# Every second load of adj issued by ScalarE instead of SyncE

### Which function is being tuned?

```python
def reference(x, adj, L0_gnn_h):        # x, h: 8192 x 128; adj: 8192 x 8192; all float32
    y = 0.9 * (adj @ x) + 0.1 * L0_gnn_h
    return _layernorm(x + y, axis=-1)   # (v - mean) / sqrt(var + 1e-5)
```

### What was edited?

The adj loads with odd numbers (25 of 51) are issued by ScalarE, on its own DMA queue; SyncE skips these and issues all else in the order of before. ScalarE issues the loads that need no place to be freed before anything else it does. Any other it issues ahead of its work on load number `RAW_NEEDS + 1`, after a wait for the same count of `rest_ready` that SyncE waited for.

```diff
+BY_ACT = [load for n, load in enumerate(load for load in LOADS if load[0] == "adj") if n % 2]
...
+ACT_ISSUES = {i: [load for load in BY_ACT if (RAW_NEEDS[load] and RAW_NEEDS[load] + 1) == i] for i in range(len(LOADS))}
...
+        def source_of(load):
+            what, n = load
+            if what == "own":
+                return x_own[:, own_columns(n)]
+            if what == "late":
+                return x_late[:, late_columns(n)]
+            return adj[ENDS[n] - P * columns(n):ENDS[n]].rearrange("(p w) -> p w", p=P)
+
         @block.sync
         def _(sp):
             for load in LOADS:
-                what, n = load
+                if load in BY_ACT:
+                    continue
                 if load in RAW_NEEDS and RAW_NEEDS[load]:
                     sp.wait_ge(rest_ready, RAW_NEEDS[load])
...
-                sp.dma_start(raw_of(load), source).then_inc(landed[load], 16)
+                sp.dma_start(raw_of(load), source_of(load)).then_inc(landed[load], 16)
...
+            for load in ACT_ISSUES[0]:
+                act.dma_start(raw_of(load), source_of(load)).then_inc(landed[load], 16)
+
             act.wait_ge(eps_ready, 1)
             nc.scalar.activation(unused_root[:, :], eps_quarter[:, :], ACT.Sqrt)
             for load in LOADS:
+                for issued in ACT_ISSUES[AT[load]]:
+                    if RAW_NEEDS[issued]:
+                        act.wait_ge(rest_ready, RAW_NEEDS[issued])
+                        act.dma_start(raw_of(issued), source_of(issued)).then_inc(landed[issued], 16)
                 what, i = load
```

### What does the profiler show before the change?

The page is one execution under the profiler, slowest core; times in us unless marked ns, Lnnn a source line. Parts: engine busy times, 40 slices in busy tenths (PEclk is TensorE's granted clock), DMA queues, the critical chain, the costliest instruction groups (busy, mean ns, idle before and its releaser), DMA issues.

```text
span 131.8 us, 1381 instructions; the slowest of 8 cores (128.9 to 131.8 us)
## 1 busy us (share of the span) xinstructions
PE 103.3 (78%) x488; PEld 82.6 (63%) x488; DVE 88.7 (67%) x84; ACT 76.5 (58%) x70; POOL 10.8 (8%) x26
## 2 busy tenths in 40 slices
PE   0009799759393999999658959999999989999960
PEld 0007477447262788766535737888866779889960
DVE  0027295559073999867676959868677869789762
ACT  4133755290509578663566766586666776678731
POOL 3000000000000000000000000000000002953700
PEclk9999999995999599999999999999999999999999
DMA  2999999999999999999999999999999999997121
GB/s 74 150 291 318 385 317 339 333 332 339 325 352 316 305 350 337 313 352 350 308 333 347 330 336 344 307 327 335 318 323 326 320 330 305 310 311 235 64 77 40
DMA packets 9366, 38.88 MB, mean 295 GB/s; under 512 B 1040, under 2 KB 1936, under 8 KB 7184
## 3 DMA queue, kind: packets, MB, share of 16 engines
q1 hardware_dynamic: 9360, 38.80, 90.5%
HBM read 38.27 MB, written 0.52 MB: 294 GB/s over the span
## 4 chain that ended last, share of the span: by engine, by line
DMA 56%; PE 17%; ACT 11%; DVE 9%; issue 2%; SPq 2%; DVEq 0%; ACTq 0%
DMA raw<-adj 56%; PE acc L532 10%; ACT head L378 9%; DVE rest L476 7%; PE tail L532 6%; SPq L267 2%; PE rows L583 1%; ACT late_head L378 1%; DVE residual L397 1%; DVE late_rest L476 1%; ACT normed L389 0%; DVE centered L495 0%; DVE stats L424 0%; PE rows L574 0%; PE rows_low L574 0%
## 5 line engine op out<-in xcount | busy, mean ns | idle before, releaser
L476 DVE TENSOR_TENSOR rest<-raw,head 128x1024 fp32r<-128x1024 f32 (+4 forms) x51 | 77.6, 1547 | 31.3 <-ACT head L378 26.3
L378 ACT CAST head<-raw 128x1024 fp32r<-128x1024 f32 (+4 forms) x51 | 66.2, 1309 | 43.2 <-DMA raw<-adj 29.1
L532 PE MATMUL acc<-head 128*128 128x512 f32 x56 | 17.2, 430 | 12.0 <-ACT head L378 12.0
L532 PEld LDWEIGHTS acc<-head 128*128 128x128 f32 x56 | 10.5, 202 | 17.6 <-ACT head L378 15.9
L532 PE MATMUL acc<-head,rest 128*128 128x512 f32 x56 | 18.5, 414 | 0.0
L532 PE MATMUL acc<-rest,head 128*128 128x512 f32 x56 | 18.2, 408 | 0.0
L532 PE MATMUL acc<-head,own_head 128*128 128x512 f32 x16 | 7.1, 535 | 11.0 <-ACT head L378 10.9
L532 PE MATMUL tail<-head,late_head 128*128 128x256 f32 x52 | 13.9, 296 | 1.0 <-ACT head L378 1.0
L532 PE MATMUL tail<-head,late_rest 128*128 128x256 f32 x52 | 13.2, 282 | 0.0
L532 PEld LDWEIGHTS acc<-rest,head 128*128 128x128 f32 x56 | 11.2, 201 | 2.6
L532 PEld LDWEIGHTS acc<-head,rest 128*128 128x128 f32 x56 | 11.1, 199 | 2.6
(11 more groups left out here) (65 smaller groups left out, 66.5 us busy)
## 6 DMA issues: line engine op xcount, KB each, us to landing
raw<-adj SPq DMA_DIRECT2D x14, 1152.0 KB, 18.3
raw<-adj SPq DMA_DIRECT2D x25, 512.0 KB, 19.6
raw<-adj SPq DMA_DIRECT2D x3, 1024.0 KB, 13.3
raw<-adj SPq DMA_DIRECT2D x7, 256.0 KB, 16.6
raw<-x_late SPq DMA_DIRECT2D x3, 512.0 KB, 17.7
own<-x_own SPq DMA_DIRECT2D x2, 256.0 KB, 8.3
residual<-h SPq DMA_DIRECT2D x1, 384.0 KB, 22.6
last_x<-x_late SPq DMA_DIRECT2D x1, 256.0 KB, 19.1
```

What stands on the lines that cost most here:

```text
L378: nc.scalar.copy(head_of(load), raw_of(load)).then_inc(head_ready, 1)
L476: nc.vector.tensor_tensor(rest_of(load), raw_of(load), head_of(load).bitcast(fp32), ALU.subtract).then_inc(rest_ready, 1)
L532: last = nc.tensor.matmul(bank, x_part(i, first + j), ring[:, at + cols.start:at + cols.stop], start=opens, stop=closes and ends)
```

### How fast was the old version?

| | before |
|---|---|
| median of 3 runs | 133.03 us (132.27 to 133.97) |
| the profiled execution | 133.93 us, span of its slowest core 131.8 us |
| spans of the 8 cores | 128.9 to 131.8 us |
| TensorE: matmuls, weight loads busy | 103.3 us (78%), 82.6 us (63%) |
| VectorE busy | 88.7 us (67%) |
| ScalarE busy | 76.5 us (58%) |
| DMA queue of SyncE | 38.80 MB in 9,360 packets, 90.5% of 16 engines' span |

### Faster or slower?

Change in run time: +6.1%.

The changed kernel takes 141.37 us (median; 140.89 to 141.42) against 133.5 us for the kernel before in the same comparison: a ratio of 1.061, 95% interval 1.057 to 1.066. All eight cores are longer, 135.7 to 139.6 us against 128.9 to 131.8 us. So it is slower, by 8 us, and outside the range that was given.

A forecast was written before the change was run, and what follows sets the result against it. The prediction took the DMA transfers to bound the kernel (38.8 MB at about 330 GB/s, 118 us); its terms summed to nothing in the middle and some tenths of a us either way at the end: 133.2 us, 130.6 to 136.5.

The forecast's parts named there:

- The engines stay busy, and no byte is added: Third to thirty-sixth slice: sixteen DMA engines busy over 90% at 305 to 350 GB/s; the change removes no byte.
- The first of a pair may land with the second: Transfers: two queues sharing the engines let a pair's first load land with its second, costing another 3.5 us of queue.
- the 14 us of queue that remain: Load queue: of 20 us, about 3 go to issuing one step behind and 3.5 to landing; some 14 us remain.
- A wait for the rest: ScalarE before its issues: a rest of 2.56 us against a cast of 2.11 us, so near 0.5 us, often nothing.
- a pair takes ScalarE 5.2 us: ScalarE, per pair of 1,152 KB loads: 4.2 + 0.5 + 0.5 = 5.2 us.
- it keeps up with the 7.1 us of transfers: ScalarE keeps up, needing 5.2 us per pair of loads that the transfers take 7.1 us to bring.
- the sum on the path is nothing: Whole path: nothing in the middle, and some tenths of a us either way at the end.
- Issues: ScalarE: 25 issues moved to it, at 0.95 us for two, 12 us in all, on an engine busy 76.5 of 131.8 us.
- The strongest way to slower: Kernel end: last large pieces land 1.6 us later, two us more from issues holding up casts: 136.5 us; slower had 0.24.

### Why was the prediction wrong?

It was argued that the transfers bound the kernel, that twenty microseconds of queued loads hide any late issue or late landing, and that the time would stay within 2% (133.2 us, at most 136.5). It came out at 141.37 us, 6.1% slower. In what follows a piece is one load of adj, counted from 0 in the order of use; ScalarE casts it, and then VectorE makes its rest.

**The main cause is two things that cost more together than apart: the second queue makes pieces land out of the order of use, so that the data come late (the cast of piece 4 by 6.6 us), and ScalarE's casts, which now stand behind its waits for VectorE (8.4 us in 6 places), can no longer make up for it.** With both, but all loads after the start on SyncE's queue, the kernel took 1.043 of before; with only the start on two queues it took 1.008, and with only the waits 1.013. With the issues moved one step further back, so that the waits are over when ScalarE comes to them, the time of the change was 1.030 of before instead of 1.061, about half of the loss.

There is a third part. With the first eight loads put back on SyncE's queue, so that nothing is late at the start, the kernel still took 1.050, and 1.041 when the waits were taken out too. So the later loads on ScalarE's queue cost 4.1% by themselves. In that kernel SyncE's loads took 20 us to land and ScalarE's 12, and pieces came in pairs; but 21 loads of 8 KB that nothing reads, issued on ScalarE's queue at the places of those loads, with all adj on SyncE's, cost 3.5% as well, so whether the order of landing makes this part stays open.

Point by point:

- *The engines stay busy, and no byte is added: right.* The plateau stays at about 320 GB/s and the loads end near 122 us in both kernels. On this the Trainium skill, "DMA: Bandwidth & Descriptors", section "Issuing engines are not separate DMA queues", says that a second issuing engine saves only the time of issuing; the equal rate agrees.
- *The first of a pair may land with the second, 3.5 us later, and the 14 us of queue that remain absorb it: the step that failed first.* The full queue protected the rate, not the order. In the first 23 us ScalarE's queue moved 3.92 MB and SyncE's 2.40 MB in nearly equal numbers of packets (565 and 613), so pieces 5 and 7 came in while piece 2 and the second block of the core's own x were wanted: the cast of piece 4 was 6.6 us late, not 3.5. The Trainium skill, "DMA: Bandwidth & Descriptors", section "Queues, rings and completion order", states that an engine takes turns between its queues by the packet; the equal counts agree (its packet is of some 9 to 17 descriptors, so the profile's packets need not be the same unit).
- *A wait for the rest is 2.56 minus 2.11 us, near 0.5 us, and often nothing: right on average, wrong in its form.* The 8.4 us over 21 issues are 0.4 us each, but they came as six waits of 0.6 to 2.3 us, each with an issue of 0.33 to 0.36 us inside. The difference of two durations forgot that VectorE also makes the rests of x (1.22 us) and the residual (0.95 us), which left it a whole piece behind ScalarE at the wait of 2.3 us; and that the load between may be a short one: at the wait before 72.75 us a rest of 2.56 us stood against a cast of 1.05 us. The wait also keeps ScalarE at these places from being more than one load ahead of VectorE, where the ring of cast pieces (7,168 columns, 2,304 for a large piece) has room for three.
- *So a pair takes ScalarE 5.2 us, it keeps up with the 7.1 us of transfers, and the sum on the path is nothing: the step that failed most.* Keeping up is enough for a kernel that is on time. Late, it has to be faster than the transfers. With only the start on two queues, the casts of pieces 8 to 18 took 32.3 us against 37.5 us before, and a lag of 6.5 us ended as 0.8%. With the change they took 38.5 us. The waits alone, in a kernel that is on time, cost 1.3%; start and waits together 4.3%.
- *The clock was left out.* In the changed kernel TensorE's clock fell after stretches in which it was partly idle. Stretches of 5 us (busy time of TensorE's matmuls, its weight loads, VectorE, ScalarE and GpSimd, then the granted clock, DMA share, GB/s):

```profile
70.00:75.00 5.00, 2.92 (x14) 2.10 (x12) 3.44 (x3) 3.18 (x3) 0.00 (x0) 1.00 1.03 358
75.00:80.00 5.00, 5.00 (x15) 3.98 (x16) 4.97 (x2) 2.26 (x2) 0.00 (x0) 0.66 0.97 305
...
85.00:90.00 5.00, 2.04 (x7) 1.62 (x8) 2.01 (x1) 3.06 (x2) 0.00 (x0) 0.89 0.99 339
90.00:95.00 5.00, 5.00 (x19) 4.00 (x18) 4.12 (x4) 2.10 (x2) 0.00 (x0) 0.77 1.00 324
```

  After 2.92 and 2.04 us of work in 5 us, the granted clock falls to 0.66 and 0.77: part of the stretch at 1.2 GHz instead of 2.4. The run of 102 matmuls from 87.96 us on took 25.05 us at a granted clock of 0.93, against 23.43 us at 1.00 in the kernel with only the start on two queues: by this estimate 1.6 us of the 8.
- *Issues: sized too high, and not the cause by their time.* The 21 later ones take 0.33 to 0.36 us each and the first four 2.17 us together, some 9.5 us in all, not 12, on an engine that still idles.
- *The strongest way to slower, 136.5 us, had the right side and the wrong place.* It put the late landing at the last pieces. There nothing waited on a landing: from 114.94 us on ScalarE of the changed kernel cast 16 pieces without a wait in between,

```profile
114.94 10.99 ACT L394 CAST head<-raw 128x1024 fp32r<-128x1024 f32 x16
```

  since each was there when its turn came. The time was lost earlier: the cast of piece 2 was 4.3 us late, and that of piece 24, at 97.8 us, 10.0 us.

### What carries over to other kernels?

A full transfer queue hides late issues only as long as loads land in the order of use; here the two queues got nearly equal numbers of packets, and a later load on the emptier queue passed the one that was wanted next. In this kernel, an issue that had to wait for another engine cost most where the kernel was late already: such an issue should not stand in the order of an engine that feeds the chain, or it should stand where the wait is surely over. And test an engine not by whether it keeps up with the bound, but by what it has left to catch up with when something comes late.

### What did the runs show of the hardware that was not expected?

- Twenty-one extra loads of 8 KB on the second queue, 168 KB beside 38.8 MB, made the kernel 3.5% slower with rows of 512 bytes and 6.8% slower with rows of 64 bytes. With the larger rows they are 672 packets:

```profile
q10 hardware_dynamic: 672, 0.17, 0.9%
```

  by the profile they take 0.9% of the engines' time, so their own time does not explain it. Where the time goes was not found.
- Two queues did not draw more at the start: 259 to 287 GB/s over the first 23 us on the eight cores, against 260 to 287 with one.
